# A graph kernel: key tables and two of three batch norms built inside the third node pass

## The edit

`a_pass(3)` also reads the records sorted by source, turns them into keys, writes the key rows out and builds the new `same` in 28 chunks of 7 tiles, at tiles 46, 51, ..., 181 or when the old chunk has been used. The norms of layers 1 and 2 run in it in steps of a few tiles from tiles 60 and 88; the third layer stays in a block of its own. Pass 3 has two accumulator banks (`ps`) instead of four, and the outer products at its end are summed in four parts. Tables that pass 3 still reads get copies (`laterh`, `snodeh`). In all three passes the two edge rows of a tile are issued by ScalarE instead of SyncE. `structure_block` keeps only its first use, with the degrees.

```diff
-        def a_pass(k, gout):
+        def a_pass(k, gout, norms):
...
-                ps = [c2.enter_context(nc.psum_tensor(f"a{k}_ps{b}", [P, 512], F32)) for b in range(RING)]
+                NPS = 2 if k == 3 else RING
+                ps = [c2.enter_context(nc.psum_tensor(f"a{k}_ps{b}", [P, 512], F32)) for b in range(NPS)]
                 pg = [c2.enter_context(nc.psum_tensor(f"a{k}_pg{b}", [P, XW], F32)) for b in range(2)]
-                pq = c2.enter_context(nc.psum_tensor(f"a{k}_pq", [P, 512], F32))
-                pairs, qsum = tmp("pairs", [P, 4, 4, ET]), tmp("qsum", [P, 4, 4])
+                banks = [c2.enter_context(nc.psum_tensor(f"a{k}_pq{b}", [P, 512], F32)) for b in range(4 if k == 3 else 1)]
+                pq = banks[0]
+                PART = ET // 4
+                pairs, qsum, qpart = tmp("pairs", [P, 4, 4, PART]), tmp("qsum", [P, 4, 4]), tmp("qpart", [P, 4, 4])
...
+                    C = 7
+                    sj, rev = rec, tmp("rev", [P, P])
+                    tf, tk, spec, repn = scnt[:, 0:ET], scnt[:, ET:LO], sbase[:, 0:ET], sbase[:, ET:LO]
...
+                    chunks = flat.rearrange("(c u) p -> c (u p)", u=C)
+                    chunk_at = {max(C * c + C - 1, 46 + 5 * c): c for c in range(ET // C)}
+                    norms.begin("a3", 0, banks)
+                    norm_at = {60 + 28 * layer: layer for layer in range(2)}
...
-                        def boundary(u):
-                            sp.wait_ge(t_ready, u + 1)
-                            sp.dma_start(edges[0, u:u + 1, 0:W1], ty[0:1, u % R7, 0, 0:W1]).then_inc(rows_out[u % R7], 16)
-                            sp.dma_start(edges[1, u:u + 1, 0:W1], ty[P - 1:P, u % R7, 0, 0:W1]).then_inc(rows_out[u % R7], 16)
+                        def later_keys(u):
+                            if u == 2:
+                                sp.dma_start(sj[:].rearrange("p u c -> p (u c)"), srows.rearrange("(p u) c -> p (u c)", p=P)).then_inc(back, 16)
+                                sp.dma_start(rev[:], d["rev"]).then_inc(back, 16)
+                            if u == 3:
+                                for t, x in ((tm, "tm"), (pi2, "pi2"), (ubase, "ubase")):
+                                    sp.dma_start(t[:], d[x]).then_inc(tables_in, 16)
+                            if u == 16:
+                                sp.wait_ge(placed, 2)
+                                sp.dma_start(tf[1:P, :], keyJ[0:P - 1, :]).then_inc(kdone, 16)
+                                sp.dma_start(tf[0:1, 0:ET - 1], keyJ[P - 1:P, 1:ET]).then_inc(kdone, 16)
+
+                        def later_rows(u):
+                            if u == 28:
+                                sp.wait_ge(turnc, 1)
+                                sp.dma_start(flat.rearrange("(x u) p -> u x p", x=2), turned[:]).then_inc(flat_out, 16)
+                            if u == 36:
+                                sp.wait_ge(flat_out, 16)
+                            if u + 2 in chunk_at:
+                                c = chunk_at[u + 2]
+                                if c >= 2:
+                                    sp.wait_ge(built, c - 1)
+                                sp.dma_start(rowb[:, c % 2].rearrange("p u j -> p (u j)"), chunks[c:c + 1, :].to_broadcast((P, C * P))).then_inc(row_in[c % 2], 16)
+
+                        def norm_loads(u):
+                            if 5 <= u < 16:
+                                norms.load(sp, u - 5)
 
...
+                            if k < 3 and u >= 3:
+                                store(u - 3)
+                            if k == 3:
+                                later_keys(u)
+                                later_rows(u)
+                                norm_loads(u)
+                        if k < 3:
+                            for u in range(ET - 3, ET):
                                 store(u)
...
                             nc.scalar.activation(ty[:, r, 1, 0:W1], ty[:, r, 0, 0:W1], ACT.Copy, scale=scale[:, u:u + 1]).then_inc(yt_ready, 1)
+                            act.dma_start(edges[0, u:u + 1, 0:W1], ty[0:1, r, 0, 0:W1]).then_inc(rows_out[r], 16)
+                            act.dma_start(edges[1, u:u + 1, 0:W1], ty[P - 1:P, r, 0, 0:W1]).then_inc(rows_out[r], 16)
                             if u >= 1:
                                 keep(u - 1)
+                            if k == 3 and u - 18 in norm_at:
+                                norms.deviation(act, norm_at[u - 18])
...
+                        def later_order(u):
+                            H = ET // 2
+                            if u == 6:
+                                v.memset(tf, -1.0).then_inc(placed, 1)
+                                dve.wait_ge(back, 32)
...
+                            if u == 28:
+                                dve.wait_ge(lc_spread, 1)
+                                link(v.tensor_tensor(spec, keyJ[:], banks[3][:, 0:ET], ALU.is_equal))
+                                link(v.tensor_tensor(spec, spec, rep[:], ALU.mult))
+                                dve.sem_inc(spec_ready, 1)
+                                link(v.tensor_tensor(repn, rep[:], spec, ALU.subtract))
+                                link(v.tensor_scalar(tk, repn, -FAR, FAR, ALU.mult, ALU.add))
+                                link(v.tensor_tensor(tk, tk, keyJ[:], ALU.add))
+                                link(v.tensor_copy(hidn[:], tk))
...
+                        def later_same(u):
+                            if u in chunk_at:
+                                c = chunk_at[u]
+                                dve.wait_ge(row_in[c % 2], 16 * (c // 2) + 16)
+                                dve.wait_ge(mw_ready, C * c + C)
+                                v.tensor_tensor(same[:, C * c:C * c + C, :], rowb[:, c % 2], keyK[:, C * c:C * c + C, None].to_broadcast((P, C, P)),
+                                                ALU.is_equal).then_inc(built, 1)
+
+                        def norm_steps(u):
+                            for start, layer in norm_at.items():
+                                if u == start:
+                                    if layer == 0:
+                                        norms.first_weights(dve, link)
+                                    norms.moments(dve, link, layer, 0)
+                                for j in range(1, 5):
+                                    if u == start + 4 * j:
+                                        norms.moments(dve, link, layer, j)
+                                for j in range(5, 8):
+                                    if u == start + 4 * j - 1:
+                                        norms.moments(dve, link, layer, j)
...
-                                             sides[:, :, 1, :].rearrange("p u j -> p j u")[:, None, :, :].to_broadcast((P, 4, 4, ET)), ALU.mult))
-                        link(v.tensor_reduce(qsum[:], pairs[:], AX.X, ALU.add))
-                        link(v.tensor_scalar(qsum[:], qsum[:], quad[:, 0:1], None, ALU.add))
+                        for part in range(0, ET, PART):
+                            link(v.tensor_tensor(pairs[:], sides[:, part:part + PART, 0, :].rearrange("p u i -> p i u")[:, :, None, :].to_broadcast((P, 4, 4, PART)),
+                                                 sides[:, part:part + PART, 1, :].rearrange("p u j -> p j u")[:, None, :, :].to_broadcast((P, 4, 4, PART)), ALU.mult))
+                            link(v.tensor_reduce(qpart[:], pairs[:], AX.X, ALU.add))
+                            if part == 0:
+                                link(v.tensor_scalar(qsum[:], qpart[:], quad[:, 0:1], None, ALU.add))
+                            else:
+                                link(v.tensor_tensor(qsum[:], qsum[:], qpart[:], ALU.add))
...
+                        def norm_products(u):
+                            for start, layer in norm_at.items():
+                                for j in range(1, 5):
+                                    if u == start + 4 * j - 2:
+                                        norms.products(pe, layer, j)
+                                for j in range(5, 7):
+                                    if u == start + 4 * j + 1:
+                                        norms.products(pe, layer, j)
+
...
-                            if u >= RING:
-                                pe.wait_ge(t_ready, u - RING + 1)
-                            pe.matmul(ps[u % RING][:, 0:W1], mw[:, u % RING, :], xs[:, r, 0:W1], start=True, stop=True).then_inc(ps_ready, 1)
+                            if u >= NPS:
...
+                            if k == 3:
+                                later_products(u)
+                                norm_products(u)
...
+        class LayerNorms:
+
...
+            def deviation(self, act, k):
+                act.wait_ge(self.dv, 7 * (k - self.first) + 5)
+                nc.scalar.activation(self.var[:], self.var[:], ACT.Sqrt).then_inc(self.sq, 1)
...
+            def products(self, pe, k, j):
```

(166 more changed lines are left out.)

354 lines of the change are left out of this document (155 added, 199 removed).

## The computation

```
def conv(h, W, b):                      # deg counts dst, self loops included
    return segment_sum((h @ W)[src] * (dinv[src] * dinv[dst])[:, None], dst) + b
h = x
for W, b, g, be in layers:              # 3 layers, 256 wide, float32
    h = bn(conv(h, W, b), g, be)        # mean and variance over all nodes
x = layernorm(x + h)
hop = [x]
for _ in range(3):                      # here src is the row and dst the column
    hop.append(segment_sum(edge_weight[:, None] * hop[-1][dst], src))
return layernorm(x + einsum("nik,iok->no", stack(hop, 2), weight))
```

## Where the time went without the edit

| what | us |
|---|---|
| median of three runs | 4877.97 |
| the profiled execution, and its span | 4880.16, 4878.4 |
| busy over the span: PE, DVE, ACT, POOL | 3764.3, 2395.4, 1909.0, 2387.8 |
| first load of `sorted_block` | 2276.48 |
| first load of `structure_block` | 2288.75 |
| first load of `norm_block` | 2378.21 |
| start of its second and third layer (TensorE) | 2434.62, 2476.21 |
| first load of the dense pass | 2518.72 |
| pass 1, SyncE's four issues for a tile (1294.20 to 1295.74) | 0.31, 0.25, 0.36, 0.43 |

### Profiler output for the unedited kernel

One profiled execution on the slowest core, in us unless ns is written; L12 is line 12 of the kernel. 1 busy time (PEld: TensorE's weight loads), 2 busy tenths in 40 slices (PEclk: granted clock), 3 DMA queues, 4 the chain that ended last, 5 costly groups with the idle time before them and its releaser, 6 DMA issues. The chain is left out here.

```text
span 4878.4 us, 77306 instructions
## 1 busy us (share of the span) xinstructions
PE 3764.3 (77%) x17758; PEld 2893.8 (59%) x17758; DVE 2395.4 (49%) x11027; ACT 1909.0 (39%) x5298; POOL 2387.8 (49%) x2373
## 2 busy tenths in 40 slices
PE   3877677487677756664269999888799699999998
PEld 2233466366455645553147777666577588888887
DVE  4988200055433444444347777666577544444343
ACT  0055344233233312220016666666577533333332
POOL 0775446765477567773000000354455456666664
PEclk9799999799899978776569999999899899999999
DMA  3035899588677845553228888799788633333332
GB/s 119 12 45 162 301 401 367 175 255 251 178 211 214 239 128 150 146 136 93 93 86 279 281 282 286 243 270 267 208 256 254 189 110 115 113 115 114 115 115 86
DMA packets 634513, 910.26 MB, mean 187 GB/s; under 512 B 117777, under 2 KB 508480, under 8 KB 634170
## 3 DMA queue, kind: packets, MB, share of 16 engines
q1 hardware_dynamic: 526762, 683.53, 44.1%
q0 software_dynamic: 107424, 223.06, 17.1%
HBM read 602.91 MB, written 349.88 MB: 195 GB/s over the span
## 5 line engine op out<-in xcount | busy, mean ns | idle before, releaser
L1756 PE MATMUL h_pz<-l1w,h_xT 128*128 128x256 f32 x3136 | 723.7, 384 | 1.5 <-issue 1.5
L1061 PE MATMUL a_ps<-a_xs,a_mw 128*128 128x257 f32 x1176 | 454.8, 474 | 342.2 <-DVE a_mw L922 179.6
L1619 POOL DMA_INDIRECT h_xs<-z_rows,other x196 | 195.2, 996 | 1013.3 <-DVE h_xs L1826 833.7
L1756 PEld LDWEIGHTS h_pz<-l1w,h_xT 128*128 128x128 f32 x3136 | 580.1, 190 | 86.3 <-issue 1.9
L759 PEld LDWEIGHTS a_pg<-a_ty 128*128 128x128 f32 x2352 | 500.7, 214 | 101.4 <-ACT a_ty L894 5.1
L759 PE MATMUL a_pg<-a_ty 128*128 128x260 f32 (+1 forms) x2352 | 548.1, 360 | 3.8 <-ACT a_ty L894 3.8
L1619 POOL DMA_INDIRECT h_xs<-hop,idxh x392 | 396.7, 1012 | 215.6 <-PE h_ps L1775 137.4
L825 POOL DMA_INDIRECT a_xs<-l_rows,idx x392 | 398.4, 1016 | 155.7 <-issue 102.4
L1061 PEld LDWEIGHTS a_ps<-a_xs,a_mw 128*128 128x128 f32 x1176 | 202.8, 216 | 430.2 <-DVE a_mw L922 233.4
L1332 PE MATMUL z_pz<-hmap,z_xT 128*128 128x256 f32 x1568 | 421.4, 392 | 22.8 <-ACT z_xT L1382 22.2
L894 ACT ACTIVATE a_ty<-a_ty,dinv2rep 128x257 f32<-128x257 f32 x392 | 199.4, 509 | 546.7 <-DVE a_ty L935 281.9
(11 more groups left out here) (445 smaller groups left out, 7816.3 us busy)
## 6 DMA issues: line engine op xcount, KB each, us to landing
g_xr<-in_xw SPq DMA_DIRECT2D x98, 556.0 KB
l_rows<-g_xr SPq DMA_DIRECT2D x98, 556.0 KB
l_rows<-a_ty SPq DMA_DIRECT2D x392, 139.0 KB
z_hin<-l_rows SPq DMA_DIRECT2D x98, 556.0 KB
z_rows<-z_o SPq DMA_DIRECT2D x98, 520.0 KB
a_xd<-l_rows SPq DMA_DIRECT2D x392, 128.5 KB
z_xin<-in_x SPq DMA_DIRECT2D x98, 512.0 KB
n_zin<-z_rows SPq DMA_DIRECT2D x392, 128.0 KB
```

What stands on the lines that cost most here:

```text
L1061: pe.matmul(ps[u % RING][:, 0:W1], mw[:, u % RING, :], xs[:, r, 0:W1], start=True, stop=True).then_inc(ps_ready, 1)
L1619: pool.indirect_dma_start(xs[:, r, :], None, table_of, bass.IndirectOffsetOnAxis(ap=idx[:, u:u + 1], axis=0), bounds_check=top, oob_is_err ...
L1756: last = pe.matmul(pz[u % 2][:], xT[:, r, c, :], kept_w[c // 2][:, c % 2, :], start=(c == 0), stop=(c == 7))
```

## Measured

Change in run time: -3.6%.

The changed kernel took 4697.52 us, the median of four runs (4695.49 to 4712.13), against 4881.33 us before (4874.37 to 4885.35): a ratio of 0.9635, 95% interval 0.9616 to 0.9654, or 183.8 us less.

The account below looks back on a forecast made before the run. The prediction took GpSimd to bound the third pass and SyncE's queue pass one. From 4878 us it took 195 for work leaving the path, added 30 for GpSimd held up, took 15 for edge rows: 4698 us, range 4655 to 4745.

Parts of the forecast that it names:

- What leaves the path: Between third and dense pass: of some 242 us only the last norm layer and its start stay, so about 195 us leave.
- That lumps of norm work would hold GpSimd up: Third pass: lumps on TensorE and VectorE hold up GpSimd, whose scatter waits for VectorE three tiles behind its gather; 30 us.
- The size of that cost: Third pass: 30 us added for lumps of moved work that hold GpSimd up and are not made good.
- the products of a layer's covariance: Third pass: about 13 us of covariance products on TensorE in one lump, twice, part of the 30 us.
- That SyncE's four issues set the tile time of pass one: Pass one: SyncE's queue sets 1.58 us a tile; without edge rows 1.5 us, saving 15 us, little more from pass two.
- The way to the other side: Third pass: two accumulator banks and ScalarE's two transfers cost each tile over 1 us, 4890 us; slower by over 0.2%: 0.02.

Follow-up runs that it names:

- the norms alone: The changed kernel with the sorting and structure stages put back behind the third pass, norms of layers one and two left in it: 4770.42 us.
- the keys alone: The changed kernel with the norms of layers one and two put back in the block behind the third pass: 4751.58 us.

## Looking back

### Why the prediction was right, and where its terms were off

The main cause of the measured outcome is that two stages and two of three norm layers left the path, where they had run alone between the third pass and the dense pass. That stretch went from 242.2 to 42.3 us, 199.9 us less, and the third pass, which took the work in, grew by only 39.6 us, and 2.3 us at its end. Put back alone behind the pass, the two norm layers made the kernel 54.1 us slower than the changed one, and the sorting and structure stages made it 72.9 us slower. The forecast was 4698 us and the median 4697.52, but that closeness is luck: no term was met that closely, and errors of opposite sign nearly cancel.

*What leaves the path* was put at 195 us, since 5 us were set aside to start the last layer's block. There was no such start: its weights had been loaded in the pass, its first product ran 0.1 us after the block's first load, the block took 42.3 us, and 199.9 us left.

*That lumps of norm work would hold GpSimd up* was the right mechanism. In the third pass GpSimd issues a gather and a scatter for each tile with 0.30 us between them and has no time to catch up, so what it waits is lost. In the kernel before, the scatter of a tile came 9.3 us behind its gather, and VectorE had finished the tile only 2.0 us earlier; a stop of TensorE or VectorE that is longer than these 2.0 us makes GpSimd wait. Its wait for VectorE's last step rose from 4.5 to 43.0 us. With the scatter five tiles behind the gather instead of three, and all the moved work left in place, that wait fell to 7.9 us and the pass from 564.4 to 530.2 us, 5.4 above the pass before.

*The size of that cost* was the term that was mis-sized: 30 us forecast, 39.6 measured in the pass, 41.9 with its end. Three things were wrong in it. First, the products of a layer's covariance were priced at about 13 us a lump. In the norm block of before they took 12.3 us (2400.78 to 2413.05), at a granted clock of 0.50, the 1.2 GHz level. In the pass both lumps took 6.5 us at 1.00, the 2.4 GHz level. In the 20 us before the products TensorE was busy 4.4 us in the block (2380 to 2400); in the pass it was busy 12.9 of the 17 us before those of layer one (1900 to 1917). The Trainium skill, TensorE: Matmul & The Clock Gate, part 1, says that the clock gate is set by how busy TensorE has been, and the trace agrees with that. Second, the small steps counted for more than the big lumps: the two covariance lumps made GpSimd wait 4.46 and 2.89 us, 7.4 of the 30.5 us that it waited around the norm steps. The variance products of layer one, 3.06 us at a clock of 0.50, made it wait 2.96 us. Third, the forecast counted only waits, while 9.3 us came from GpSimd's transfers becoming longer beside the builds of the key matrix; with these builds cut to one element the transfers were as short as before and the pass 8.0 us shorter.

Some 10 us of the 39.6 appear only where norms and keys are in the pass together (14.4 and 14.8 us alone, one execution each). They lie in GpSimd's waits around the norm steps, 30.5 us with both against 13.1 with the norms alone and 1.8 with the keys alone, and they stayed with the builds cut. Two of these waits, 2.96 and 3.09 us, follow products that ran at a clock of 0.50 and took 1.4 us longer than at the 1.00 that they had with the norms alone. That the lower clock accounts for 1.4 us of each is an estimate; what makes the rest is open. TensorE's waits for which the trace names no releaser were 29.3 us before, 47.6 with the norms alone, 115.9 with the keys alone and 92.1 with both. That would fit gathers that land later beside the 28 loads of key rows, 448 KB each, and use up the 2.0 us, but it was not isolated, and with the keys alone it cost little.

*That SyncE's four issues set the tile time of pass one*, 1.58 us, and that ScalarE's queue would take half of them for nothing, held: pass one fell from 364.0 to 346.6 us and was back at 363.9 with the edge rows on SyncE again. The forecast of 15 us was low: the two passes gave 19.8 us in the profiled executions, 24.3 to 28.9 us in four other kernels with the same two passes, and with the edge rows back on SyncE and nothing else changed the kernel took 26.8 us more. The 1.58 us were one tile; over tiles 10 to 195 of pass one a tile took 1.68 us on average before and 1.56 after, with the DMA share at 0.90. The Trainium skill, DMA: Bandwidth & Descriptors, section "Issuing engines are not separate DMA queues", says that transfers issued from several engines run on the same 16 DMA engines and that only the sequencer's time for issuing is saved. The trace agrees, and here that time bounded a pass.

*The way to the other side*, two accumulator banks and ScalarE's issues costing over 1 us a tile in the third pass, has nothing to it. The kernel before with two banks took 525.2 us for that pass instead of 524.8, and with the edge rows back on SyncE the pass of the changed kernel became 3.9 us shorter, 0.02 us a tile.

The profiled execution of the changed kernel was 8.8 us late before the first changed instruction, which explains 8.8 of the 15.6 us between its gain of 168.2 us and the 183.8 us of the medians. Its passes one and two were slow too, 738.7 us against 729.6 to 734.2 in four other kernels with the same two passes, which is of the size of the rest.

### What to carry to other kernels

Work that runs alone between two stages costs its whole length; inside a stage bound by another engine it costs only what it makes that engine wait or work longer. To know the price, look at how long an operand lies ready before the bounding engine takes it: here the distance of three tiles, 9.3 us from gather to scatter, left only 2.0 us, too little for stops of 3 to 6.5 us, and five tiles instead of three gave 39.5 us. A queue whose issues follow each other without a pause is a bound of its own, even where the engine's busy share is zero.

### What the runs showed of the hardware

A VectorE instruction can lengthen GpSimd's issue of an indirect transfer. In pass three of the changed kernel 16 of the 392 transfers took 1.26 to 1.91 us instead of 1.02, each beside a build of the key matrix, one VectorE instruction of 1.08 us that reads two tiles in SBUF. Two others took 1.15 and 1.23 us beside norm steps. Timeline of the kernel after:

```profile
2101.62 1.02 POOL L822 DMA_INDIRECT l_rows<-a_ty,sidx  x1 [0.30 <-issue]
...
2102.42 1.09 DVE L1063 TENSOR_TENSOR same<-a_rowb,keyK 128x896 bf16<-128x896 f32 x1
2102.95 1.46 POOL L829 DMA_INDIRECT a_xs<-l_rows,idx  x1 [0.30 <-issue]
...
2104.71 1.02 POOL L822 DMA_INDIRECT l_rows<-a_ty,sidx  x1 [0.30 <-issue]
```

The transfer that begins at 2102.95, while the build runs until 2103.51, takes 0.44 us more than the others. The one before it, which began before the build did, takes 1.02 us. The start decides: all 20 transfers that began 0.07 to 0.91 us after the start of one of the 28 builds ended 0.85 to 0.90 us after the end of that build, and none that began before a build was longer than 1.03 us. With the builds cut to one element no recorded transfer of the pass was longer than 1.13 us, and with the builds moved out of the pass and the norm steps left in it none was longer than 1.10 us. The Trainium skill, SBUF — State Buffer, section "Who interferes with whom", says that a VectorE instruction with two SBUF inputs contends with a GpSimd instruction that reads SBUF. An indirect transfer takes its indices from there in this kernel, and the trace agrees; that it is the second input, and not something else of the build, no run here isolates.

The same covariance products took 6.5 us in the pass, at a granted clock of 1.00, and 12.3 us (2400.78 to 2413.05) in the block of before, where the granted clock was 0.50 and TensorE had been busy 4.4 us of the 20 before 2400. So small products that are moved into a stage that keeps TensorE busy can become shorter. It is not certain: the clock changed between both levels all through the pass (0.77 on average over 1890 to 1940), and the variance products of layer one, before which TensorE had been idle for 4.77 us up to 1931.75, met the lower one (3.06 us, 3.22 in the block).
